# Pairwise products of 64 rows, stored through three buffers of six fields in place of two of eight

## The edit

Three product buffers of six fields take the place of two of eight. A tile is cut into units of 6, 6, 6, 6, 4 and 4 fields (the first into 2, 4, 6, 6, 6, 4 and 4), which makes 97 units. The operand slots go from ten to seven, and the loads are cut to fit them: eight tiles are loaded at the start in place of ten, and the other eight later, as slots come free.

```diff
-SLOTS = 10
-BUFFERS = 2
+SLOTS = 7
+BUFFERS = 3
 DOUBLED = 2
-GROUP = 8
+GROUP = 6
 PAD = 8
 DOUBLED_PAD = 32
-FIRST_GROUPS = (2, 6, 8, 8, 8)
-
-LOADS = ((0, 1), (1, 4), (4, 7), (7, 10), (10, 11), (11, 14), (14, 16))
+FIRST_GROUPS = (2, 4, 6, 6, 6, 4, 4)
+GROUPS = (6, 6, 6, 6, 4, 4)
+
+LOADS = ((0, 1), (1, 4), (4, 7), (7, 8), (8, 11), (11, 14), (14, 15), (15, 16))
...
-    first_plan, f = [], 0
-    for k in FIRST_GROUPS:
-        first_plan.append((f, f + k))
-        f += k
-    plan = [(f, f + GROUP) for f in range(0, F, GROUP)]
-    assert first_plan[-1][1] == F
+    def groups(sizes):
+        ends = list(accumulate(sizes))
+        assert ends[-1] == F and max(sizes) <= GROUP
+        return [(end - k, end) for end, k in zip(ends, sizes)]
+
+    first_plan, plan = groups(FIRST_GROUPS), groups(GROUPS)
```

More of the change, by code:

```diff
@@ L1 @@
 from contextlib import ExitStack
+from itertools import accumulate
 import concourse.bass as bass
```

## What the kernel has to compute

```python
x = r_inputs.reshape(2048, 32, 64)            # float32
xt = jnp.transpose(x, (0, 2, 1))              # (2048, 64, 32)
had = jnp.einsum('bhd,bmd->bhmd', xt, xt)     # (2048, 64, 64, 32)
had = had.reshape(2048, 32, 64, 64)
iu, ju = jnp.triu_indices(64, k=1)            # 2016 pairs
y = had[:, :, iu, ju].reshape(2048, -1)       # (2048, 32 * 2016), float32
```

## The kernel as it stood

| | |
|---|---|
| median of 3 runs | 1271.84 us (1270.77 to 1275.41) |
| the profiled execution's own time | 1270.88 us |
| its span | 1269.0 us |
| VectorE (DVE) busy | 895.9 us, 71% |
| GpSimd (POOL) busy | 731.3 us, 58% |
| ScalarE (ACT) busy | 32.4 us, 3% |
| moved by the 16 transfer (DMA) engines | 545.42 MB, mean 430 GB/s |

### One profiled run, no edit

One profiled execution on the slowest core, in us unless ns is written; L12 is line 12 of the kernel. 1 busy time (PEld: TensorE's weight loads), 2 busy tenths in 40 slices (PEclk: granted clock), 3 DMA queues, 4 the chain that ended last, 5 costly groups with the idle time before them and its releaser, 6 DMA issues.

```text
span 1269.0 us, 2462 instructions
## 1 busy us (share of the span) xinstructions
DVE 895.9 (71%) x1107; ACT 32.4 (3%) x34; POOL 731.3 (58%) x1110
## 2 busy tenths in 40 slices
DVE  5776866866577675776776776876866866866862
ACT  1000000000000000000000000000000000000000
POOL 5664655755466564665665664665665665655651
DMA  9999999999999999999999999999999999999998
GB/s 407 440 416 434 449 428 425 449 425 426 434 431 425 445 431 425 423 433 445 423 433 423 445 433 423 425 449 427 426 423 449 429 423 450 427 425 449 423 427 364
DMA packets 10387, 545.42 MB, mean 430 GB/s; under 512 B 1152, under 2 KB 1152, under 8 KB 1152
## 3 DMA queue, kind: packets, MB, share of 16 engines
q1 hardware_dynamic: 9360, 528.49, 96.4%
q10 hardware_dynamic: 1008, 16.78, 3.2%
HBM read 16.78 MB, written 528.48 MB: 430 GB/s over the span
## 4 chain that ended last, share of the span: by engine, by line
DMA 62%; DVE 36%; ACT 0%; issue 0%; DVEq 0%; ACTq 0%
DMA out_dram<-products 62%; DVE products L143 36%; DMA even_odd<-x_dram 0%; ACT even_twice L113 0%; ACT even_twice L114 0%; DVEq L77 0%; DVEq L152 0%; ACTq L125 0%
## 5 line engine op out<-in xcount | busy, mean ns | idle before, releaser
L143 DVE TENSOR_TENSOR products<-even_twice,even_odd 128x976 f32<-128x976 f32 (+18 forms) x1105 | 895.7, 887 | 347.7 <-DMA out_dram<-products 341.2
L168 POOL TENSOR_TENSOR products<-even_odd 128x112 f32<-128x112 f32 (+17 forms) x1105 | 731.0, 710 | 510.0 <-DMA out_dram<-products 505.4
L113 ACT COPY even_twice<-even_odd 128x992 f32<-128x992 f32 x16 | 15.8, 989 | 1058.4 <-DVE products L143 1051.9
L114 ACT COPY even_twice<-even_odd 128x1024 f32<-128x1024 f32 x16 | 16.1, 1009 | 0.0
L121 ACT ACT_TABLE_LOAD x1 | 1.3, 1283 | 2.7 <-issue 2.7
L146 DVE MEMSET even_twice<- 128x32 f32 x2 | 0.1, 85 | 0.8 <-PEq L214 0.8
L170 POOL MEMSET even_odd<- 128x8 f32 x1 | 0.1, 105 | 0.3 <-POOLq L214 0.3
L214 POOL MEMSET const-float32-0.0<- 128x1 f32 x1 | 0.1, 99 | 0.2 <-issue 0.2
L121 ACT COPY warm<-even_odd 128x8 f32<-128x8 f32 x1 | 0.2, 198 | 0.0
L214 POOL MEMSET const-bfloat16-1.0<- 128x1 bf16 x1 | 0.1, 102 | 0.0
L214 POOL MEMSET const-uint8-127<- 128x1 uint8 x1 | 0.1, 102 | 0.0
## 6 DMA issues: line engine op xcount, KB each, us to landing
out_dram<-products SPq DMA_DIRECT2D x63, 8064.0 KB, 24.1
even_odd<-x_dram ACTq DMA_DIRECT2D x4, 3072.0 KB, 27.8
out_dram<-products SPq DMA_DIRECT2D x1, 6048.0 KB, 25.1
even_odd<-x_dram ACTq DMA_DIRECT2D x2, 1024.0 KB, 15.3
even_odd<-x_dram ACTq DMA_DIRECT2D x1, 2048.0 KB, 29.5
out_dram<-products SPq DMA_DIRECT2D x1, 2016.0 KB, 16.4
```

What stands on the lines that cost most here:

```text
L113: nc.scalar.copy(twice[:, :, 0:D - 1], even[:, :, 1:D]).then_inc(even_doubled, 1)
L114: nc.scalar.copy(twice[:, :, D - 1:W], even).then_inc(even_doubled, 1)
L143: return nc.vector.tensor_tensor(place(buffer, k, i, m), first, second, MULT)
L168: return nc.gpsimd.tensor_tensor(place(buffer, k, i, m), first, second, MULT)
```

## A guess before measuring

The prediction took the 16 transfer engines to bound the kernel. From 1272 us it took 6 us recovered by more queued work and added 3 us for the cutting's packets: 1269 us, between 1262 and 1278.

## Measured

Run time stayed within half a per cent, up by 0.29%.

| | before | after |
|---|---|---|
| median | 1271.33 us (20 runs, 1270.67 to 1276.39) | 1275.46 us (20 runs, 1275.30 to 1275.64) |
| ratio to before, 95% interval | | 1.0029 (1.0022 to 1.0035) |
| span of the profiled execution | 1269.0 us | 1273.5 us |
| instructions | 2462 | 3615 |

By the ratio the change makes the kernel 0.29% slower; the medians differ by 4.1 us. The time lies within the predicted range and within 0.5%, but on the other side of the time before: 2 to 3 us less were forecast. One correction to the description of the change: the kernel loads seven tiles at the start, not eight. The load of tile 7 is issued after tile 0 has been computed, so nine tiles come later, in loads of 1, 3, 3, 1 and 1.

A forecast was written before the change was run, and what follows sets the result against it.

The forecast's parts named there:

- the direction: Whole kernel: 1269 us against 1272; faster by over 0.5% 0.22, within 0.5% 0.61, slower 0.17.
- The bound: All 545.42 MB go through the same 16 transfer engines, which bound the kernel; VectorE waits, the transfers do not.
- the mean share of 16 engines, 1.00: Undisturbed stretch of 19 us: the engines' share given as 1.01 at 435 GB/s, so transfers have no gap to fill.
- the stated range: Time of the whole changed kernel: between 1262 and 1278 us around the predicted 1269 us.
- the sum: Whole kernel: 1272 - 6 (recovered by more queued work) + 3 (cutting) = 1269 us.
- A third buffer recovers 6 us of some 10: Stretches where loads push stores, and the long stretch: more queued work recovers 6 of some 10 us.
- The 15 us of the span above 1254 us: Span of 1269 us against 1254 us for its bytes: all a third buffer can win from; about 1.7 and 3 us stay.
- the estimate from 435 GB/s: All transfers of the kernel: 545.42 MB at 435 GB/s are 1254 us.
- The cutting costs 3 us of packets: Stores, 65 become 97: 297 more packets on each engine cost 3 us, or 12 us if none were hidden.
- the 40 that the two queues' means had given as a bound: Each packet: fixed part of 0.04 us, estimated from two queues; paid in full with nothing recovered, 1284 us.
- Extra instructions fall into idle time: VectorE and GpSimd: their extra instructions fall into their idle time; no term for them in the sum.
- the sign: Whole kernel: forecast of 1269 us lay below 1272 us; slower by over 0.5% was given 0.17.

## Review

### Why the prediction missed the direction

**What made the kernel slower.** The main cause of the 4.1 us is the cutting into smaller units, by its extra instructions more than by its extra packets. Units computed in halves and stored whole, 2210 more instructions and not one more store packet, took 7.0 us more; in proportion, an estimate, the change's 1153 instructions cost 3.7 us. Stores cut in two, 585 more packets on each of the 16 transfer engines, took 4.0 us more; in proportion the change's 296 cost 2.0 us. The slowest transfer engine sets the end: its last store ends 4.6 us later in the trace (1268.1 to 1272.6 us). It is held up by packets that are each a few ns longer, 2.6 us in sum from 800 to 1200 us before and 3.8 us after, about 3.3 ns for each instruction executed. With all later loads left out, the changed units with three buffers are still 4.13 us slower than units of eight with two (1253.60 against 1249.47 us), so the moved loads aren't the cause.

**The bound was right, the instrument was not.** The prediction said that transfers bound the kernel and that VectorE waits; both held (VectorE's busy time grew from 895.9 to 931.0 us, in idle time). But it took the mean share of 16 engines, 1.00, for the state of the one that ends last. The end is set by one engine, 3.6 us behind the bulk before and 7.1 us after. That the time still lies in the stated range is owed to its width, 16 us, and not to the sum.

**"A third buffer recovers 6 us of some 10": this step failed.** The 15 us of the span above 1254 us were read as time lost in the stretches with loads. The packet records divide them otherwise: the packets at their most frequent durations are 1258.3 us, 4.3 above the estimate from 435 GB/s, because every packet has 8 ns of its own and loads are slightly slower; 1.7 us lie before the first packet and 0.9 behind the last semaphore; 8.0 us are what the slowest engine has beyond that, most of it in its lengthened packets: at 2.6 us in 400 us, an estimate for the whole kernel is 8.2, from which the overlap of 3 to 4 ns between packets takes some 2. A buffer takes none of it away: with three buffers and more instructions it is 3.8 us in the same 400. The third buffer does what was said of it, but on losses that the change itself brings: the moved loads cost 3.5 us when put alone into the kernel with two buffers, and with three buffers later loads cost nothing beyond their bytes (21.9 us saved without them, 22.0 of packets). And it is needed for the small units: nearly the same units with two buffers took 1290.08 us. It paid for the change's other parts and had nothing left to give.

**"The cutting costs 3 us of packets": about right.** By the packets' durations it was 8 ns a packet, not the 40 that the two queues' means had given as a bound. 256 more data packets on each engine are 2.0 us, 32 semaphore packets 0.3 and 8 more load packets 0.1, together 2.4 (1.4, if the overlap of 3 to 4 ns is taken off). Stores cut in two, 520 more data and 65 more semaphore packets on each engine, took 4.0 us more.

**"Extra instructions fall into idle time": this step failed, and the sign with it.** The prediction priced them at nothing. On VectorE and GpSimd they do fall into idle time, but they cost time on the transfer engines, which have none to spare. Units computed in halves and stored whole, with 2210 more instructions and not one more store packet, took 7.0 us more; the slowest engine's added time rose from 2.6 to 5.1 us in 400. The change adds 1153 instructions, and with them 8 instruction packets. A fetch takes 309 ns, and the store packet behind it is mostly about 90 or 350 ns longer, which makes two engines late; the slowest engine loses as much or more through its many slightly longer packets. The Trainium skill ("Runtime: NRT & Kernel Launch", section "Instruction fetch mechanics") calls the cost of crossing into the next block of instructions "mostly hidden". Here the measurement differs: no engine waits for instructions, but a fetch takes transfer time from an engine that has none to spare. That different queues take turns on the same transfer engine is in the skill too ("DMA: Bandwidth & Descriptors", "Queues, rings and completion order"), and the records agree: each fetch lies without a gap between two packets of one engine.

**Set right, the sum is** 1271.3 + 2.0 (packets) + 3.7 (instructions) - 0.5 (at most what the loads had cost before: 8.0 less the 7.5 us of two buffers without later loads) = 1276.5 us; 1275.46 were measured. The 1.0 us between is not accounted for.

**What stays open.** What lengthens the packets of the slowest engine: their sum follows the number of instructions, but no record shows another transfer, and the recording of the instructions itself could be it. What the third buffer costs or gives apart from the smaller units. Why the moved loads cost two buffers 3.7 us and the loads of before at most 0.5. And why the kernel before scatters from 1270.67 to 1276.39 us, where the changed one stays within 0.34 us.

### What to carry to other kernels

When transfers bound a kernel, look at the slowest transfer engine, not at the mean share: the last semaphores of a store tell how far it lags and how much of the span is its own work, which no buffer gives back. Price a finer cut by packets and by instructions, as both cost time on the engines that are full; instructions in idle time of their own engine are not free. And set a third buffer against what it has to displace: here it only made good the losses of the smaller units and of the moved loads that paid for its room.

### What the runs showed of the hardware

- The duration of a store packet is very regular: 593 ns for each 16128 bytes and 8 ns more, from 16 to 64 KB; a semaphore packet takes 9 ns. On one engine a packet starts 3 to 4 ns before the one ahead of it ends.
- Instructions come in 8192 bytes for about 128 of them, through the same 16 engines. Each fetch took 309 ns, and the store packet behind it was mostly about 90 or 350 ns too long. Two of the three late engines carry them.
- The third late engine carries none between 800 and 1200 us, but its packets are longer by 3.1 to 3.4 ns in sum for each instruction executed: 2.6 us in these 400 us with 2462 instructions in the kernel, 3.8 with 3615 and 5.1 with 4672.
- The buffers' slack seems to limit how far engines drift apart: the slowest lagged by 3.6 us in the kernel before, by 7.1 with three buffers, and by 0.1 us in the two-buffer kernel with units of 5 and 6, where all engines ran dry in every cycle.
